# Setting a tile's layers between pieces of the next tile's gram in a DLRM tower kernel

## The chip, the cores and the metric

One core of one Trainium2 chip. The metric is the device time of one execution in microseconds (us), the median of several runs.

## The reference

For each of 512 rows, 26 embedding rows of 128 numbers are fetched by index and put beside a dense vector; all pairs of the 27 vectors are multiplied; the 351 products and the dense vector go through three layers.

```python
e = jnp.stack([tbl_0[ids[:, 0]], tbl_1[ids[:, 1]], ...], axis=1)
all_vecs = jnp.concatenate([dense_proj[:, None, :], sparse_embs], axis=1)
interactions = jnp.einsum('bnd,bmd->bnm', all_vecs, all_vecs)
rows, cols = np.triu_indices(n, k=1)
interact_flat = interactions[:, rows, cols]
z = jnp.concatenate([dense_proj, interact_flat], axis=1)
h = jnp.concatenate([z, r_dense_proj], axis=1)
h = jnp.maximum(h @ W_top1 + b_top1, 0.0)
h = jnp.maximum(h @ W_top2 + b_top2, 0.0)
y = h @ W_top3
```

Everything is float32; W_top1 is 607 x 512, W_top2 512 x 256, W_top3 256 x 1.

## The kernel before

The 512 rows are four tiles of 128. Every engine's program is written out by hand, and an engine does its work strictly in that order; semaphores order the engines against each other.

- Eleven small tables are read whole, and TensorE picks their rows by products with one-hot matrices (`pick`, L290) for all four tiles at once. This is the first half of the time, up to 57 us. The change doesn't touch it.
- The other 15 tables are gathered by GpSimd, one indirect DMA for each table and tile (L256): 60 of them, tile by tile.
- `turn(i)` (L301): TensorE transposes up to four gathered blocks into one of two banks of PSUM; ScalarE or VectorE copies them into `VT` (`copy_turned`, L192). There are 17: 0 to 3 for tile 0, 4 to 7 for tile 1, 8 to 11 for tile 2, 12 to 16 for tile 3. `USERS` is the order in which `turn` and `turn_pairs` take the two banks by turns; each waits until the bank's last user but one was copied away.
- `gram(t, first, end)` (L319): the products of all pairs, 32 groups of four rows, each row a 128x27 by 128x27 product in a quarter of TensorE's columns. A float32 product is two matmuls in the trace, so a gram is 256 matmuls and 256 weight loads. It needs every `turn` of its tile, and, as there is one set of gram banks, all three of VectorE's transposes (`z_ready`) of the tile before.
- `square(t)` (VectorE, L618 and L624): three times, a transpose out of the gram banks into `Z`, then two to four copies that pack `Z` into `packed`.
- `turn_pairs(t, r)` (L346) transposes a packed third, ScalarE copies it to `ZT` (`copy_pairs`, L506), and `layer1_pairs` (L353) multiplies it with the weights, in two halves of four matmuls in the trace. `layer1_dense` (L338) is the dense part, eight matmuls. `layer2` (L366) is sixteen in two halves, `layer3` (L379) four. `relu1` and `relu2` are on ScalarE and VectorE.

TensorE's order around the change: the whole gram of tile 0, then the layers of tile 0, then gram 1 in three pieces of 10, 11 and 11 groups with `layer1_dense(1)` and half of `layer2(0)` between them, then the layers of tile 1, and so on. The four numbers of `PARTS` are the cuts.

Of the kernel before, what the change touches and what calls it, by code (L numbers as in the profile page):

```python
# [13 lines left out]
Q = 32  # L14
# [40 lines left out]
USERS = [0, 1, 2, 3, 4, 5, 6, (0, 0), 7, (0, 1), (0, 2), 8,  # L55
         9, (1, 0), 10, (1, 1), (1, 2), 11,
         (2, 0), 12, (2, 1), (2, 2), 13, 14, 15, 16, (3, 0), (3, 1), (3, 2)]

PARTS = {1: (10, 21), 2: (10, 21), 3: (3,)}
# [20 lines left out]
def build(nc, idx_in, hot_ids_in, denseT_in, tables, rows_on, w1_dense_in_, w1_pair_in_, w2_in_, cols_in_, out):  # L80
# [6 lines left out]
    with ExitStack() as ctx:  # L87
# [173 lines left out]
        def _(pe):  # L261
# [32 lines left out]
            def turn(i):  # L294
                t, a, b = TURNS[i]
                if i == 0:
                    pe.wait_ge(ident_ready, 1)
                wait_bank(pe, i)
                for at in range(a, b):
                    pe.wait_ge(gathered[t % EMBS][at], DMA * (t // EMBS + 1))  # L300
                    last = pe.transpose(turn_ps[:, bank(i), at - a, :], emb[:, t % EMBS, at, :], ident[:])  # L301
                last.then_inc(turned, 1)
# [26 lines left out]
            def layer1_dense(t):  # L329
                if t == 0:  # L330
                    pe.wait_ge(w1_sum_ready, 1)
                    pe.wait_ge(dense_here, DMA)
                    pe.wait_ge(vt_hot, NG - 1)
                else:
                    pe.wait_ge(h1_act, CH * t)
                    pe.wait_ge(h1_dve, CH * t)
                for o in range(C1):
                    pe.matmul(h1_ps[:, o // CH, o % CH, :], w1_dense[:, 0, o * P:(o + 1) * P],  # L338
                              denseT[:, t * P:(t + 1) * P], start=(o % CH == 0), stop=False, skip_group_check=True)
# [58 lines left out]
            layer1_dense(0)  # L398
            gram(0, 0, Q)

            turn(6)
            turn_pairs(0, 0)
            turn(7)
            layer1_pairs(0, 0, 0)
            turn_pairs(0, 1)
            layer1_pairs(0, 0, 1)
            layer1_pairs(0, 1, 0)
            turn_pairs(0, 2)
            layer1_pairs(0, 1, 1)
            turn(8)  # L410
            layer1_pairs(0, 2, 0)
            layer1_pairs(0, 2, 1)
            a, b = PARTS[1]
            gram(1, 0, a)
            layer1_dense(1)
            gram(1, a, b)
            layer2(0, 0)
            turn(9)
            gram(1, b, Q)

            layer2(0, 1)
            turn_pairs(1, 0)
            turn(10)
            layer1_pairs(1, 0, 0)
            layer1_pairs(1, 0, 1)
            turn_pairs(1, 1)
            layer3(0)
            layer1_pairs(1, 1, 0)
            layer1_pairs(1, 1, 1)
            turn_pairs(1, 2)  # L430
            turn(11)
            layer1_pairs(1, 2, 0)
            layer1_pairs(1, 2, 1)
            a, b = PARTS[2]
            gram(2, 0, a)
            layer1_dense(2)
            gram(2, a, b)
            layer2(1, 0)
            gram(2, b, Q)

            layer2(1, 1)
            turn_pairs(2, 0)
            turn(12)
# [7 lines left out]
            turn(13)  # L451
            layer1_pairs(2, 2, 0)
            layer1_pairs(2, 2, 1)
            turn(14)
            layer2(2, 0)
            layer2(2, 1)
            turn(15)
            turn(16)
            a, = PARTS[3]
            gram(3, 0, a)  # L460
            layer3(2)
            layer1_dense(3)
            gram(3, a, Q)
# [17 lines left out]
        def _(act):  # L481
# [43 lines left out]
            def copy_y(t):  # L525
                act.wait_ge(y_done, t + 1)
                act.copy(y[:, t * P:(t + 1) * P], y_ps).then_inc(y_ready, 1)
# [26 lines left out]
            copy_turned(act, act.copy, 6)  # L554
            copy_pairs(0, 0)
            copy_turned(act, act.copy, 7)
            copy_pairs(0, 1)
            copy_pairs(0, 2)
            copy_turned(act, act.copy, 8)
            relu1(0)  # L560
            copy_turned(act, act.copy, 9)

            copy_pairs(1, 0)
            relu2(0)
            copy_turned(act, act.copy, 10)
            copy_pairs(1, 1)
            copy_pairs(1, 2)
            copy_y(0)
            relu1(1)

            copy_pairs(2, 0)
            relu2(1)
            copy_turned(act, act.copy, 12)
            copy_pairs(2, 1)
            copy_pairs(2, 2)
            copy_y(1)
            relu1(2)
            copy_turned(act, act.copy, 14)
# [11 lines left out]
        def _(dve):  # L590
# [22 lines left out]
            def square(t):  # L613
                dve.wait_ge(gram_done, t + 1)
                src = gram_ps[:, :, 0:GB * NV].rearrange("p h (g a) -> p a h g", a=NV)
                for r in range(NR):
                    a0, a1 = RECTS_OF[r][-1][0], RECTS_OF[r][0][1]
                    dve.transpose(Z[:, a0 - 1:a1 - 1, :], src[:, a0:a1]).then_inc(z_ready, 1)  # L618
                    dve.wait_ge(z_ready, NR * t + r + 1)
                    if t >= 1:  # L620
                        dve.wait_ge(zt_done, NR * t)
                    for a0, a1, w, place in RECTS_OF[r]:
                        dst = packed[:, place:place + (a1 - a0) * w].rearrange("p (a n) -> p a n", n=w)
                        last = dve.tensor_copy(dst, Z[:, a0 - 1:a1 - 1, 0:w])  # L624
                    last.then_inc(packed_ready, 1)

# [27 lines left out]
            relu1(0)  # L654
            square(1)
            copy_turned(dve, dve.tensor_copy, 11)
            relu1(1)
            square(2)
            copy_turned(dve, dve.tensor_copy, 13)
# [60 lines left out]
```

## Time and profile before

| | us |
|---|---|
| median of 3 runs | 118.17 (117.72 to 118.47) |
| the profiled execution, its time | 118.14 |
| the profiled execution, its span of instructions | 116.3 |
| TensorE matmuls busy | 102.4 (88% of the span) |
| VectorE, ScalarE, GpSimd busy | 63.2, 39.1, 68.5 |

The span runs from the first to the last instruction; 1.8 us of the time lie around it. A matmul's row begins when it starts and lasts until its modelled end, so matmuls that follow each other overlap, and the distance between starts is the price of one. "issue" is idle time for which the profile shows no semaphore.

### The profile page before, as it was taken

Reading aid. Unit: us, or ns where it says so; the run is one execution under the profiler, and the core shown is the slowest. Engines: PE = TensorE matmul, PEld = TensorE weight load, DVE = VectorE, ACT = ScalarE, POOL = GpSimd, SP = SyncE. Lnnn points to the kernel's source line nnn. Section 1 sums busy time; section 2 is a strip of 40 time slices with the busy share of each in tenths; the row PEclk is TensorE's granted clock in tenths of the full one; section 3 lists DMA queues with packets and bytes.
Section 4 is the critical chain, followed back from the end, with each engine's and each line's share of the span. In section 5 each row is a group of like instructions: output and inputs, shape, how many; then the busy total and the mean of one; then the engine's idle time right before and its main releaser. Section 6 shows DMA issues by size and latency. Waiting matters only on the chain.

```text
span 116.3 us, 3475 instructions
## 1 busy us (share of the span) xinstructions
PE 102.4 (88%) x1516; PEld 81.6 (70%) x1516; DVE 63.2 (54%) x132; ACT 39.1 (34%) x65; POOL 68.5 (59%) x70
## 2 busy tenths in 40 slices
PE   5988989699999999999985899999984999775892
PEld 2434868488888788888864698877873979572880
DVE  0089999999999999995100810081201604208021
ACT  4353394760770940710310540242200424300122
POOL 3378878877777777777677677677677000000000
PEclk9999999999999999999999999999999599999999
DMA  3799887999993111121122212122222100000000
GB/s 79 234 350 362 247 268 258 310 423 397 387 391 110 45 45 48 45 70 48 45 59 59 51 52 66 51 52 61 54 56 62 28 0 0 6 0 6 0 6 0
DMA packets 5543, 14.05 MB, mean 121 GB/s; under 512 B 1620, under 2 KB 2008, under 8 KB 5528
## 3 DMA queue, kind: packets, MB, share of 16 engines
q1 hardware_dynamic: 3320, 9.37, 22.1%
q0 software_dynamic: 1920, 3.94, 12.3%
q10 hardware_dynamic: 288, 0.52, 1.6%
q8 instruction: 12, 0.20, 0.7%
q14 instruction: 3, 0.02, 0.1%
HBM read 13.82 MB, written 0.00 MB: 119 GB/s over the span
## 4 chain that ended last, share of the span: by engine, by line
PE 70%; DVE 14%; issue 8%; DMA 4%; ACT 2%; SPq 0%; DVEq 0%
PE h_ps L290 15%; PE gram_ps L290 14%; PE h_ps L353 11%; PE gram_ps L319 11%; DVE onehot L602 8%; PE tail_ps L366 6%; PE turn_ps L301 5%; DMA ids_all<-in_hot_ids 4%; DVE low L610 3%; PE h_ps L338 3%; PE tail_ps L379 2%; PE turn_ps L346 2%; ACT VT L499 1%; DVE Z L618 1%; PE gram_ps L278 1%
## 5 line engine op out<-in xcount | busy, mean ns | idle before, releaser
L256 POOL DMA_INDIRECT emb<-in_tbl,idx x60 | 67.5, 1125 | 21.0 <-issue 18.0
L602 DVE TENSOR_SCALAR onehot<-ids_all,row 128x1024 fp32r<-128x1024 int16 (+1 forms) x60 | 34.0, 635 | 5.0 <-DMA ids_all<-in_hot_ids 5.0
L290 PE MATMUL h_ps<-onehot,high 128*128 128x512 f32 x44 | 17.3, 393 | 1.1 <-DVE onehot L602 1.1
L618 DVE STREAM_TRANSPOSE Z<-gram_ps 128x192 f32<-128x192 f32 (+1 forms) x12 | 5.6, 465 | 23.4 <-PE gram_ps L319 23.4
L319 PE MATMUL gram_ps<-VT 128*27 128x27 f32 x1024 | 13.0, 193 | 5.7 <-issue 4.3
L290 PE MATMUL gram_ps<-onehot,high 128*128 128x512 f32 x44 | 17.5, 397 | 0.4 <-ACT VT L499 0.4
L290 PE MATMUL gram_ps<-onehot,low 128*128 128x512 f32 x44 | 17.2, 390 | 0.0
L290 PE MATMUL h_ps<-onehot,low 128*128 128x512 f32 x44 | 17.2, 390 | 0.0
L319 PEld LDWEIGHTS gram_ps<-VT 128*27 128x27 f32 x1024 | 10.7, 104 | 8.3 <-issue 6.7
L494 ACT CAST high<-tab 128x1024 fp32r<-128x1024 f32 (+1 forms) x10 | 11.3, 1148 | 15.0 <-PE gram_ps L290 5.6
L353 PE MATMUL h_ps<-ZT,w_pair 128*128 128x128 f32 x96 | 14.6, 295 | 1.4 <-issue 1.4
L353 PEld LDWEIGHTS h_ps<-ZT,w_pair 128*128 128x128 f32 x96 | 12.9, 203 | 3.1 <-ACT ZT L506 1.4
L610 DVE TENSOR_TENSOR low<-tab,high 128x1024 fp32r<-128x1024 f32 (+1 forms) x11 | 14.0, 1306 | 0.0
L192 ACT COPY VT<-turn_ps 128x512 f32<-128x512 f32 (+1 forms) x12 | 7.7, 654 | 11.7 <-PE turn_ps L301 11.3
L506 ACT COPY ZT<-turn_ps 128x128 f32<-128x128 f32 x12 | 3.2, 265 | 24.6 <-PE turn_ps L346 24.5
L290 PEld LDWEIGHTS h_ps<-onehot,high 128*128 128x128 f32 x44 | 8.3, 188 | 3.2 <-issue 1.6
L290 PEld LDWEIGHTS gram_ps<-onehot,high 128*128 128x128 f32 x44 | 8.3, 188 | 2.5 <-ACT VT L499 0.8
L301 PE MATMUL turn_ps<-ident,emb 128*128 128x128 f32 x60 | 9.6, 284 | 0.0
L290 PEld LDWEIGHTS h_ps<-onehot,low 128*128 128x128 f32 x44 | 8.3, 188 | 1.7
L290 PEld LDWEIGHTS gram_ps<-onehot,low 128*128 128x128 f32 x44 | 8.3, 188 | 1.7
L192 DVE COPY VT<-turn_ps 128x512 f32<-128x512 f32 (+3 forms) x5 | 2.7, 560 | 11.9 <-PE turn_ps L301 11.9
L366 PE MATMUL tail_ps<-h,w 128*128 128x128 f32 x64 | 9.0, 290 | 0.1
(38 smaller groups left out, 78.7 us busy)
## 6 DMA issues: line engine op xcount, KB each, us to landing
tab<-in_tbl SPq DMA_DIRECT2D x6, 512.0 KB, 5.5
tab<-in_tbl SPq DMA_DIRECT2D x4, 640.0 KB, 7.1
ids_all<-in_hot_ids SPq DMA_DIRECT2D x4, 256.0 KB, 5.8
emb<-in_tbl,idx POOLq DMA_INDIRECT x60, 2.7
w_pair<-in_w_pair SPq DMA_DIRECT2D x1, 768.0 KB, 9.6
tab<-in_tbl ACTq DMA_DIRECT2D x2, 256.0 KB, 4.1
w_dense<-in_w_dense SPq DMA_DIRECT2D x1, 512.0 KB, 6.8
w<-in_w SPq DMA_DIRECT2D x1, 512.0 KB, 10.7
```

Of the source, the lines that this page charges most:

```text
L192: copy(VT[:, t * P:(t + 1) * P, 1 + a:1 + b], turn_ps[:, bank(i), 0:b - a, :].rearrange("d v b -> d b v")).then_inc(vt_turned[COPIER[i]], 1)
L256: pool.indirect_dma_start(emb[:, t % EMBS, at, :], None, tables[f], bass.IndirectOffsetOnAxis(idx[:, t, f:f + 1], 0)).then_inc(gathered[t ...
L290: last = pe.matmul(hot_ps[g % 2][:, j, :], w, onehot[:, (slots(g) + k) % RING, j, :], start=(part == 0 and k == 0), stop=(part == 1 and k ...
L301: last = pe.transpose(turn_ps[:, bank(i), at - a, :], emb[:, t % EMBS, at, :], ident[:])
L319: last = pe.matmul(gram_ps[j * Q:j * Q + NV, g // GB, c:c + NV], v, v, start=True, stop=True, tile_position=(0, j * Q))
L338: pe.matmul(h1_ps[:, o // CH, o % CH, :], w1_dense[:, 0, o * P:(o + 1) * P], denseT[:, t * P:(t + 1) * P], start=(o % CH == 0), stop=False ...
L353: last = pe.matmul(h1_ps[:, o // CH, o % CH, :], w1_pair[:, r, o * P:(o + 1) * P], ZT[:, r, :], start=False, stop=(r == NR - 1), skip_grou ...
L366: last = pe.matmul(h2_ps[o], w2[:, k, o * P:(o + 1) * P], h1[:, k, :], start=(k == 0), stop=(k == C1 - 1))
L494: act.copy(high[:, h % HIGHS, w], tab[:, h % TABS, w]).then_inc(high_ready, 1)
L602: dve.tensor_scalar(onehot[:, s % RING, 0:len(GROUPS[g]), :], ids_all[:, fs, :], row[:, at + k:at + k + 1], None, ALU.is_equal).then_inc(o ...
L610: dve.tensor_tensor(low[:, h % HIGHS, w], tab[:, h % TABS, w], high[:, h % HIGHS, w].bitcast(F32), ALU.subtract).then_inc(low_ready, 1)
L618: dve.transpose(Z[:, a0 - 1:a1 - 1, :], src[:, a0:a1]).then_inc(z_ready, 1)
```

## The change

- TensorE's order: gram 0 is cut into four pieces with the second half of `layer1_dense(0)` and `turn` 6, 7 and 8 between them. Gram 1 and 2 are cut into eight and seven pieces of four or five groups, and the layers of the tile before are set singly between them; `turn` 9, 12 and 14 are moved ahead of the layers of the tile before, and the other ones as the diff shows. Gram 3 has its cut at 17 in place of 3.
- `layer1_dense` is called by halves, and each half waits for one engine's `relu1`.
- `square(0)` and `square(1)`: VectorE makes all three transposes first and packs after. `square(2)` and `square(3)` stay.
- `USERS` and the orders of ScalarE and VectorE follow: on ScalarE `relu2(1)` and the copy of `turn(14)` now stand ahead of the first `copy_pairs` of tile 2.

```diff
--- before.py
+++ after.py
@@ -52,11 +52,8 @@
 COPIER = [A, A, A, A] + [A, V, A, A] + [A, A, A, V] + [A, V, A, V, V]
 
 
-USERS = [0, 1, 2, 3, 4, 5, 6, (0, 0), 7, (0, 1), (0, 2), 8,
-         9, (1, 0), 10, (1, 1), (1, 2), 11,
-         (2, 0), 12, (2, 1), (2, 2), 13, 14, 15, 16, (3, 0), (3, 1), (3, 2)]
-
-PARTS = {1: (10, 21), 2: (10, 21), 3: (3,)}
+USERS = [0, 1, 2, 3, 4, 5, 6, 7, 8, 9, (0, 0), (0, 1), (0, 2), 10, 11, 12, (1, 0), (1, 1), (1, 2), 13, 14,
+         (2, 0), (2, 1), (2, 2), 15, 16, (3, 0), (3, 1), (3, 2)]
 WARM = 16
 KEEP = 3
 
@@ -326,15 +323,14 @@
                 for _ in range(n):
                     pe.matmul(tail_ps[:, 1].rearrange("p c b -> p (c b)"), warm[:, 0:P], warm[:], start=True, stop=True)
 
-            def layer1_dense(t):
+            def layer1_dense(t, half):
                 if t == 0:
                     pe.wait_ge(w1_sum_ready, 1)
                     pe.wait_ge(dense_here, DMA)
                     pe.wait_ge(vt_hot, NG - 1)
                 else:
-                    pe.wait_ge(h1_act, CH * t)
-                    pe.wait_ge(h1_dve, CH * t)
-                for o in range(C1):
+                    pe.wait_ge([h1_act, h1_dve][half], CH * t)
+                for o in range(half * CH, (half + 1) * CH):
                     pe.matmul(h1_ps[:, o // CH, o % CH, :], w1_dense[:, 0, o * P:(o + 1) * P],
                               denseT[:, t * P:(t + 1) * P], start=(o % CH == 0), stop=False, skip_group_check=True)
 
@@ -395,52 +391,68 @@
             turn(4)
             pick(6)
             turn(5)
-            layer1_dense(0)
-            gram(0, 0, Q)
-
+            layer1_dense(0, 0)
+            gram(0, 0, 10)
+            layer1_dense(0, 1)
             turn(6)
+            gram(0, 10, 23)
+            turn(7)
+            gram(0, 23, 27)
+            turn(8)
+            gram(0, 27, Q)
+
+
+            turn(9)
+            gram(1, 0, 4)
             turn_pairs(0, 0)
-            turn(7)
+            gram(1, 4, 8)
+            turn_pairs(0, 1)
             layer1_pairs(0, 0, 0)
-            turn_pairs(0, 1)
             layer1_pairs(0, 0, 1)
+            gram(1, 8, 12)
+            turn_pairs(0, 2)
             layer1_pairs(0, 1, 0)
-            turn_pairs(0, 2)
             layer1_pairs(0, 1, 1)
-            turn(8)
+            gram(1, 12, 16)
             layer1_pairs(0, 2, 0)
             layer1_pairs(0, 2, 1)
-            a, b = PARTS[1]
-            gram(1, 0, a)
-            layer1_dense(1)
-            gram(1, a, b)
+            gram(1, 16, 20)
+            turn(10)
+            turn(11)
+            gram(1, 20, 24)
             layer2(0, 0)
-            turn(9)
-            gram(1, b, Q)
+            gram(1, 24, 28)
+            layer1_dense(1, 0)
+            layer1_dense(1, 1)
+            gram(1, 28, Q)
 
             layer2(0, 1)
+            turn(12)
+            gram(2, 0, 4)
             turn_pairs(1, 0)
-            turn(10)
+            gram(2, 4, 8)
+            turn_pairs(1, 1)
             layer1_pairs(1, 0, 0)
             layer1_pairs(1, 0, 1)
-            turn_pairs(1, 1)
             layer3(0)
+            gram(2, 8, 12)
+            turn_pairs(1, 2)
             layer1_pairs(1, 1, 0)
             layer1_pairs(1, 1, 1)
-            turn_pairs(1, 2)
-            turn(11)
+            gram(2, 12, 17)
             layer1_pairs(1, 2, 0)
             layer1_pairs(1, 2, 1)
-            a, b = PARTS[2]
-            gram(2, 0, a)
-            layer1_dense(2)
-            gram(2, a, b)
+            gram(2, 17, 22)
+            turn(13)
+            gram(2, 22, 27)
             layer2(1, 0)
-            gram(2, b, Q)
+            layer1_dense(2, 0)
+            layer1_dense(2, 1)
+            gram(2, 27, Q)
 
             layer2(1, 1)
+            turn(14)
             turn_pairs(2, 0)
-            turn(12)
             layer1_pairs(2, 0, 0)
             layer1_pairs(2, 0, 1)
             turn_pairs(2, 1)
@@ -448,19 +460,17 @@
             layer1_pairs(2, 1, 0)
             layer1_pairs(2, 1, 1)
             turn_pairs(2, 2)
-            turn(13)
             layer1_pairs(2, 2, 0)
             layer1_pairs(2, 2, 1)
-            turn(14)
+            turn(15)
             layer2(2, 0)
+            turn(16)
             layer2(2, 1)
-            turn(15)
-            turn(16)
-            a, = PARTS[3]
-            gram(3, 0, a)
+            gram(3, 0, 17)
             layer3(2)
-            layer1_dense(3)
-            gram(3, a, Q)
+            layer1_dense(3, 0)
+            layer1_dense(3, 1)
+            gram(3, 17, Q)
 
             keep_busy(KEEP)
             turn_pairs(3, 0)
@@ -552,30 +562,31 @@
             copy_picked(NG - 1)
 
             copy_turned(act, act.copy, 6)
+            copy_turned(act, act.copy, 7)
+            copy_turned(act, act.copy, 8)
+            copy_turned(act, act.copy, 9)
+
             copy_pairs(0, 0)
-            copy_turned(act, act.copy, 7)
             copy_pairs(0, 1)
             copy_pairs(0, 2)
-            copy_turned(act, act.copy, 8)
             relu1(0)
-            copy_turned(act, act.copy, 9)
-
+            copy_turned(act, act.copy, 10)
+
+            relu2(0)
+            copy_turned(act, act.copy, 12)
             copy_pairs(1, 0)
-            relu2(0)
-            copy_turned(act, act.copy, 10)
             copy_pairs(1, 1)
+            copy_y(0)
             copy_pairs(1, 2)
-            copy_y(0)
             relu1(1)
 
+            relu2(1)
+            copy_turned(act, act.copy, 14)
             copy_pairs(2, 0)
-            relu2(1)
-            copy_turned(act, act.copy, 12)
             copy_pairs(2, 1)
+            copy_y(1)
             copy_pairs(2, 2)
-            copy_y(1)
             relu1(2)
-            copy_turned(act, act.copy, 14)
             relu2(2)
             copy_y(2)
 
@@ -613,9 +624,12 @@
             def square(t):
                 dve.wait_ge(gram_done, t + 1)
                 src = gram_ps[:, :, 0:GB * NV].rearrange("p h (g a) -> p a h g", a=NV)
-                for r in range(NR):
+
+                def unfold(r):
                     a0, a1 = RECTS_OF[r][-1][0], RECTS_OF[r][0][1]
                     dve.transpose(Z[:, a0 - 1:a1 - 1, :], src[:, a0:a1]).then_inc(z_ready, 1)
+
+                def pack(r):
                     dve.wait_ge(z_ready, NR * t + r + 1)
                     if t >= 1:
                         dve.wait_ge(zt_done, NR * t)
@@ -623,6 +637,17 @@
                         dst = packed[:, place:place + (a1 - a0) * w].rearrange("p (a n) -> p a n", n=w)
                         last = dve.tensor_copy(dst, Z[:, a0 - 1:a1 - 1, 0:w])
                     last.then_inc(packed_ready, 1)
+
+                if t + 1 < T - 1:
+
+                    for r in range(NR):
+                        unfold(r)
+                    for r in range(NR):
+                        pack(r)
+                else:
+                    for r in range(NR):
+                        unfold(r)
+                        pack(r)
 
             def relu1(t):
                 dve.wait_ge(h1_done, 2 * t + 2)
@@ -652,11 +677,11 @@
             copy_turned(dve, dve.tensor_copy, 5)
             square(0)
             relu1(0)
+            copy_turned(dve, dve.tensor_copy, 11)
             square(1)
-            copy_turned(dve, dve.tensor_copy, 11)
             relu1(1)
+            copy_turned(dve, dve.tensor_copy, 13)
             square(2)
-            copy_turned(dve, dve.tensor_copy, 13)
             relu1(2)
             copy_turned(dve, dve.tensor_copy, 15)
             copy_turned(dve, dve.tensor_copy, 16)
```

## Rows read from the trace of the kernel before

**Rows 1.** The page: shares of the chain that ended last.

```profile
PE 70%; DVE 14%; issue 8%; DMA 4%; ACT 2%; SPq 0%; DVEq 0%
```

**Rows 2.** TensorE in order of time: start, length, line, count, idle before.

```profile
58.70 3.22 PE L319 MATMUL gram_ps<-VT 128*27 128x27 f32 x227 [0.18 <-ACT VT L499]
...
72.75 1.16 PE L366 MATMUL tail_ps<-h,w 128*128 128x128 f32 x8
73.74 0.60 PE L301 MATMUL turn_ps<-ident,emb 128*128 128x128 f32 x4
...
79.11 1.16 PE L353 MATMUL h_ps<-ZT,w_pair 128*128 128x128 f32 x8
...
81.82 1.10 PE L319 MATMUL gram_ps<-VT 128*27 128x27 f32 x80
82.85 1.16 PE L338 MATMUL h_ps<-denseT,w_dense 128*128 128x128 f32 x8
83.94 0.36 PE L319 MATMUL gram_ps<-VT 128*27 128x27 f32 x23
84.91 0.74 PE L319 MATMUL gram_ps<-VT 128*27 128x27 f32 x65 [0.61 <-issue]
85.58 1.16 PE L366 MATMUL tail_ps<-h,w 128*128 128x128 f32 x8
86.67 0.66 PE L319 MATMUL gram_ps<-VT 128*27 128x27 f32 x54
...
102.12 1.12 PE L319 MATMUL gram_ps<-VT 128*27 128x27 f32 x110
103.87 1.22 PE L319 MATMUL gram_ps<-VT 128*27 128x27 f32 x122 [0.64 <-issue]
```

**Rows 3.** Chain in order of time: start, length, what.

```profile
61.92 1.38 issue
...
87.33 1.69 issue
...
99.44 0.76 DVE VT L192 x2
...
106.69 1.29 issue
```

**Rows 4.** DMA queues, 86 to 88 us: packets, MB, share.

```profile
q8 instruction: 1, 0.02, 3.0%
```

**Rows 5.** The page: matmuls of the gram, busy and mean ns.

```profile
L319 PE MATMUL gram_ps<-VT 128*27 128x27 f32 x1024 | 13.0, 193 | 5.7 <-issue 4.3
```

**Rows 6.** VectorE in order of time, around square(1).

```profile
75.80 0.38 DVE L618 STREAM_TRANSPOSE Z<-gram_ps 128x192 f32<-128x192 f32 x1 [5.84 <-PE gram_ps L319]
76.22 0.37 DVE L624 COPY packed<-Z 128x78 f32<-128x78 f32 x2
...
77.15 0.64 DVE L618 STREAM_TRANSPOSE Z<-gram_ps 128x448 f32<-128x448 f32 x1
```

**Rows 7.** GpSimd in order of time: gathers 49, 50 and 57.

```profile
75.58 0.94 POOL L256 DMA_INDIRECT emb<-in_tbl,idx  x1 [0.30 <-issue]
76.83 0.94 POOL L256 DMA_INDIRECT emb<-in_tbl,idx  x1 [0.30 <-issue]
...
85.58 0.94 POOL L256 DMA_INDIRECT emb<-in_tbl,idx  x1 [0.30 <-issue]
```

**Rows 8.** Line 256, from issue to landing.

```profile
DMA to landing us min/median/max: 2.5/2.7/8.3
```

**Rows 9.** ScalarE in order of time, tile 1.

```profile
77.07 0.27 ACT L506 COPY ZT<-turn_ps 128x128 f32<-128x128 f32 x1 [2.03 <-PE turn_ps L346]
77.23 0.63 ACT L523 ACTIVATE h<-tail_ps,cols 128x128 f32<-128x128 f32 x2
77.74 0.68 ACT L192 COPY VT<-turn_ps 128x512 f32<-128x512 f32 x1
```

**Rows 10.** Busy time and granted clock by stretch.

```profile
90.00:93.40 3.40, 3.40 (x18) 3.30 (x18) 2.02 (x11) 1.45 (x4) 0.26 (x1) 0.50 0.10 24
```

## Prediction

> **What bounds the kernel now.** The page's shares of the last chain come first: TensorE holds 70% of it and "issue" another 8% [rows 1]. The change touches only what follows 57 us, so I read TensorE's rows there in order of time [rows 2] and the chain for what stands between them [rows 3]. Three kinds of loss are to be seen. (a) Gaps put down to nothing: 1.38 at 61.92, 0.61 before 84.91, 1.69 at 87.33, 0.64 before 103.87 and 1.29 at 106.69, together 5.61 us [rows 2, 3]. (b) The clock: from 90.00 to 93.40 the granted share is 0.50, the lower level of 1.2 GHz, right after the two gaps at 84 and 87, with TensorE busy all the time [rows 10]. Half of 3.4 us is 1.7 lost. (c) Waits for others, of which the longest is for VectorE's copies of `turn` 15 and 16 before gram 3, 0.76 [rows 3].
>
> **What the gaps are.** From 84.91 to the gap at 87.33 TensorE runs 65 + 8 + 54 = 127 matmuls, and from 103.87 to the one at 106.69 it runs 122 and five more (four that keep it busy and a `turn_pairs`) [rows 2, 3]. With a weight load for each and one or two semaphore instructions that is 256 instructions both times. Between 86 and 88 us one packet of 0.02 MB passes on the instruction queue [rows 4]. So TensorE's program comes in blocks of 256 instructions, and a gram eats one in half the time that it takes to fetch the next. The ends of two neighbouring gaps give the fetch: 84.91 to 89.02 (87.33 + 1.69) and 103.87 to 107.98 are both 4.11 us. Two other blocks bound it. Counting 128 pairs back from 84.30 leads to about 79.6, inside the layer-1 row of 79.11, so that one took 5.3; the one that starts 227 - 128 = 99 matmuls into gram 0, near 60.0, was there at 63.30, after 3.3. I take 4.1 and keep 3.3 and 5.3. The Trainium skill ("Runtime: NRT & Kernel Launch", section Instruction fetch mechanics) has the same blocks of 256 instructions but calls the cost of crossing into one "mostly hidden"; by that rule nothing would be won here, and the rows of 1.69 and 1.38 us say otherwise.
>
> **Prices for the walk.** A 128x128 matmul: eight of `layer2` take 73.74 - 72.75 = 0.99, so 0.124. The same eight ahead of a gram piece take 86.67 - 85.58 = 1.09 [rows 2]: entering a gram piece costs 0.10. A gram matmul: 122 in 1.22, less 0.19 for the last one's own length [rows 2, 5], is 8.4 ns; gram 0 ran at (3.22 - 0.19)/227 = 13.3 and the 80 of 81.82 at 11.4, so an undisturbed group of four rows costs 0.067. A transpose 0.11 (the row of four lasts 0.60, the last of them 0.27). From a gram's last start to VectorE about 0.25.
>
> **Part by part.**
>
> *Gram 0 and its cuts.* It enters at 58.70 as before, but the half of `layer1_dense(0)` that covered the wait for ScalarE's last copy now comes later. The part sums to 256 x 8.4 ns = 2.15, four entries 0.4, half a dense part 0.50, `turn` 6, 7 and 8 with 11 transposes 1.2, and 0.5 for the slower pace that the two long pieces keep: it ends at 63.4. The block that ran out at 61.92 lasted 8 + 227 matmuls; in the new order as many are done at the end of `turn(8)`, at 63.0, and the fetch brings the next at 60.7 + 3.3 = 64.0. So a stall of 1.1 stays, and the gram ends at 64.5, against 63.7 before; three turns are then done, and one more, `turn(9)`, follows (0.44).
>
> *VectorE's order.* Gram 1 may start once all three transposes are made: 0.38 + 0.37 + 0.64 = 1.39 [rows 6] after 64.8, with the semaphores 66.2. TensorE has only `turn(9)` to do and idles 1.2; before it idled 0.46 there. The packing of the first third is about 0.95 later, and no one waits: four groups of gram 1 (0.37) stand ahead of the first `turn_pairs`.
>
> *Tile 0's layers between gram 1.* From 66.2: eight pieces 2.15 + 0.8 = 2.95, 48 matmuls of layers 5.95, ten transposes 1.1. TensorE would reach `turn(12)` at 76.2. But that turn needs the 49th gather, issued at 75.58 and landing 2.5 to 2.7 later [rows 7, 8]: 78.2. Before, it stood at 90.8, and the gathers bound nothing. The 2 us are idle; they also swallow what this stage can lose.
>
> *Tile 1's layers between gram 2.* From 78.2: seven pieces 2.85, 48 matmuls 5.95, layer 3 0.53, eleven transposes 1.2, small waits 0.2: `turn(14)` at 88.9. The 57th gather is issued at 85.58 and lands at 88.1 to 88.3 [rows 7, 8]: it doesn't bind, by 0.6. No block of 256 in these two stages is walked in less than 4.2 (the five take 4.2, 5.2, 5.3, 4.2 and 4.2), so at a fetch of 4.1 the gaps of 0.61 and 1.69 go, by a margin of 0.1.
>
> *Tile 2's layers, with nothing between.* 40 matmuls 4.96, layer 3 0.53, ten transposes 1.1. ScalarE is new in the way: `relu2(1)` 0.63 and the copy of `turn(14)` 0.68 now stand ahead of the first copy to `ZT`, 0.27 [rows 9]; `turn_pairs(2,0)` is done at 89.5 and `ZT` there at 90.8, so TensorE waits 1.2. The last third has no turn behind which to hide its copy: 0.55. Sum 8.35: gram 3 starts at 97.3. `turn(16)` is copied behind half of `layer2(2)` (0.99 against a copy of about 0.4), so the wait of 0.76 is gone. Before, gram 3 started at 99.44 + 0.76 + 0.14 = 100.34. That is 3.0 earlier.
>
> *The rest* is the same work, with the same two block ends in it (the count differs by two instructions), so its gaps of 0.64 and 1.29 stay: 118.14 - 100.34 = 17.8.
>
> Sum: 97.3 + 17.8 = 115.1. For three blocks with a margin of 0.1 I add 0.3: 115.4. The profiled 118.14 is the median's 118.17, so nothing is shifted.
>
> **A rule against the change.** GpSimd's gathers 49 and 50 start 1.25 us apart while VectorE unfolds and packs [rows 6, 7]: no delay. The Trainium skill ("SBUF — State Buffer", section SBUF: two separate sides) warns that a VectorE copy of fp32 from SBUF to SBUF locks GpSimd out while it writes descriptors. Were it so here, two packings in one run of 1.2 us each would push the gather train, which now binds, by up to 2.4: 117.8.
>
> **The rivals.**
>
> 1. *The clock falls again, late.* The change leaves idle stretches: 1.1 and 1.2 between 63 and 66, 1.2 near 90 in tile 2. Before, 0.61 and 1.69 within 5 us came ahead of the fall [rows 2, 3, 10], while 1.38 and 0.46 near 62 did not. A fall after 66 is swallowed by the 2 us ahead of `turn(12)`; one after 90 costs 1.7 again: 117.1. For it, the new waits on ScalarE; against it, they add to less than before's 2.3.
>
> 2. *The fetch is slower than 4.1, between 4.6 and 5.0.* The blocks of 4.2 us stall by 0.4 to 0.8 each, three of them, of which the first is swallowed: 1 to 1.6 more, 116.2 to 116.8.
>
> 3. *The slower side: every block takes 5.3.* The place is tiles 0 and 1 between 64 and 89 us. Five blocks then take 26.5 in place of 23.1 (4.2 + 5.2 + 5.3 + 4.2 + 4.2, where the idle 2 us are inside), gram 0's stall is unchanged, and with 0.3 for the end: 115.4 + 3.4 + 0.3 = 119.1. It decides from about 5.1 us a block, where the loss equals the 2.8 won. For it is the one block of 5.3; against it, that block ran through stretches where TensorE's own sequencer waited for semaphores, and two others took 4.11.
>
> 4. *It doesn't do what it says.* The cuts also shift which matmuls follow a block's end; should the two gaps around gram 3 go as well, 1.9 more is won: 113.5. The counts speak against it.
>
> **How the numbers follow.** Forecast 0.52; rival 1 0.18; rival 2 0.14; the gathers held up 0.03; rival 3 0.09; rival 4 0.04. The likeliest time is 115.4, its own range 114.4 to 116.4. The range reaches down to 114.2 and up to 118.0, over rivals 1 and 2 and the held gathers, and leaves out rivals 3 and 4. A measurement of this kernel tells about 1% (1.2 us) from no change: below 117.0 lie the forecast, rival 4 and nearly all of rival 2, 0.70; within it rival 1, the gathers and a little of rival 3, 0.22; above 119.4 lies rival 3 where the clock falls beside it (120.8), 0.08.
>
> **What the profile after would show.** No "issue" gap over 0.3 us between 65 and 90; TensorE idle ahead of `turn(12)`, until about 78.2, with the gather as the one waited for; the first layer-1 matmul of tile 2 waiting about 1.2 for ScalarE; gram 3 starting near 97.3; the clock at its upper level after 70. Wrong would be: gaps at every 256th instruction in gram 1 and 2, `turn(12)` reached later than 78.5, or a clock at 0.50 after 90.

## The result, and the profile after

The changed kernel takes 114.28 us (median of four executions, 113.35 to 115.31) against 117.94 for the kernel before on the same chip: 0.967 times as long, interval 0.957 to 0.977. The forecast was 115.4. Executions of one program differ, by 2.0 us here and by up to 4.6 below, in part because in some the clock falls once for 3.4 us (about 1.7 us), so below, medians are compared with medians and profiles with profiles.

The profiled execution took 113.35 (span 111.5), its clock at the upper level throughout. The page's shares of the last chain, which answer to [rows 1], and the gram's matmuls, which answer to [rows 5]:

```profile
POOL 50%; PE 25%; issue 15%; DMA 5%; ACT 2%; DVE 1%; POOLq 0%
L316 PE MATMUL gram_ps<-VT 128*27 128x27 f32 x1024 | 12.7, 192 | 1.8 <-DVE Z L630 1.2
```

The chain now follows the gathers until the 49th has landed, as forecast. "issue" is mostly the 0.30 us between two gathers, not stalls of TensorE: the 4.3 us of "issue" ahead of gram matmuls [rows 5] are gone from the line. TensorE in order of time, start, length, line, count and idle before, answers to [rows 2]:

```profile
58.19 1.12 PE L316 MATMUL gram_ps<-VT 128*27 128x27 f32 x80 [0.61 <-ACT VT L509]
...
63.10 0.38 PE L298 MATMUL turn_ps<-ident,emb 128*128 128x128 f32 x2 [0.43 <-issue]
...
65.73 0.42 PE L316 MATMUL gram_ps<-VT 128*27 128x27 f32 x32 [1.20 <-DVE Z L630]
66.08 0.33 PE L342 MATMUL turn_ps<-ident,packed 128*128 128x128 f32 x1
...
72.64 0.33 PE L298 MATMUL turn_ps<-ident,emb 128*128 128x128 f32 x1 [0.49 <-DMA emb<-in_tbl,idx]
...
77.12 0.90 PE L298 MATMUL turn_ps<-ident,emb 128*128 128x128 f32 x4
...
88.51 0.60 PE L298 MATMUL turn_ps<-ident,emb 128*128 128x128 f32 x4
...
90.08 1.16 PE L349 MATMUL h_ps<-ZT,w_pair 128*128 128x128 f32 x8 [0.85 <-ACT ZT L516]
...
93.43 1.16 PE L349 MATMUL h_ps<-ZT,w_pair 128*128 128x128 f32 x8 [0.35 <-ACT ZT L516]
...
96.75 1.31 PE L316 MATMUL gram_ps<-VT 128*27 128x27 f32 x134
...
99.94 0.38 PE L334 MATMUL h_ps<-denseT,w_dense 128*128 128x128 f32 x1 [0.49 <-issue]
100.25 1.20 PE L316 MATMUL gram_ps<-VT 128*27 128x27 f32 x120
...
103.08 0.71 PE L349 MATMUL h_ps<-ZT,w_pair 128*128 128x128 f32 x4
```

Of the five gaps put down to nothing [rows 2, 3] two are left, 0.43 and 0.49. None lies between 65 and 90 us, and none follows gram 3: its `layer1_pairs` begins at 103.08 with no wait shown. In their place stand 1.20 for VectorE, 0.49 for a gather, 0.85 and 0.35 for ScalarE. The chain in order of time shows the 49th gather, which answers to [rows 7, 8], holding `turn(12)`:

```profile
75.08 2.57 DMA emb<-in_tbl,idx
77.65 0.04 issue
77.69 0.33 PE turn_ps L298
```

VectorE unfolds three thirds, then packs them (answers to [rows 6]):

```profile
64.50 1.18 DVE L630 STREAM_TRANSPOSE Z<-gram_ps 128x192 f32<-128x192 f32 x3 [6.64 <-PE gram_ps L316]
65.60 0.95 DVE L638 COPY packed<-Z 128x78 f32<-128x78 f32 x8
```

ScalarE has `relu2(1)` and the copy of `turn(14)` ahead of the first copy to `ZT` (answers to [rows 9]):

```profile
88.72 0.62 ACT L533 ACTIVATE h<-tail_ps,cols 128x128 f32<-128x128 f32 x2 [4.88 <-PE tail_ps L362]
89.23 0.65 ACT L189 COPY VT<-turn_ps 128x512 f32<-128x512 f32 x1
89.75 0.28 ACT L516 COPY ZT<-turn_ps 128x128 f32<-128x128 f32 x1
```

The stretch of [rows 10], where the granted clock was 0.50 (the seventh value of the row, behind the busy times of the five engines), now has 1.00:

```profile
90.00:93.40 3.40, 3.00 (x22) 2.32 (x22) 0.38 (x4) 0.81 (x4) 0.00 (x0) 1.00 0.07 19
```

### The profile page after: what moved, and what is told of

Read it like the earlier page. It is cut to its first block, busy times and chain, and to the rows that moved or that the text cites. A ratio compares the mean times of both kernels' runs of the same rounds, so it can differ in the third digit from the quotient of the medians.

```text
span 111.5 us, 3473 instructions
## 1 busy us (share of the span) xinstructions
PE 101.0 (91%) x1516; PEld 79.9 (72%) x1516; DVE 62.3 (56%) x132; ACT 39.4 (35%) x65; POOL 68.6 (61%) x70
## 4 chain that ended last, share of the span: by engine, by line
POOL 50%; PE 25%; issue 15%; DMA 5%; ACT 2%; DVE 1%; POOLq 0%
POOL emb L253 50%; PE h_ps L349 9%; PE tail_ps L362 5%; PE gram_ps L316 5%; DMA idx<-in_idx 3%; DMA emb<-in_tbl,idx 2%; PE h_ps L334 2%; PE tail_ps L375 2%; PE turn_ps L342 1%; PE turn_ps L298 1%; ACT ZT L516 1%; ACT h L533 1%; DVE Z L630 0%; POOLq L84 0%; DVE packed L638 0%
## 5 line engine op out<-in xcount | busy, mean ns | idle before, releaser
L349 PE MATMUL h_ps<-ZT,w_pair 128*128 128x128 f32 x96 | 13.6, 285 | 1.3 <-ACT ZT L516 1.2
L630 DVE STREAM_TRANSPOSE Z<-gram_ps 128x192 f32<-128x192 f32 (+1 forms) x12 | 5.1, 454 | 17.2 <-PE gram_ps L316 17.2
L349 PEld LDWEIGHTS h_ps<-ZT,w_pair 128*128 128x128 f32 x96 | 11.9, 192 | 2.8 <-ACT ZT L516 2.4
L659 DVE TENSOR_SCALAR h<-h_ps,cols 128x128 f32<-128x128 f32 x8 | 2.4, 347 | 16.5 <-PE h_ps L349 16.5
L298 PEld LDWEIGHTS turn_ps<-ident,emb 128*128 128x128 f32 x60 | 7.0, 140 | 2.4 <-DMA emb<-in_tbl,idx 1.0
```

Source lines behind the costliest of these rows:

```text
L349: last = pe.matmul(h1_ps[:, o // CH, o % CH, :], w1_pair[:, r, o * P:(o + 1) * P], ZT[:, r, :], start=False, stop=(r == NR - 1), skip_grou ...
L659: dve.tensor_scalar(h1[:, o, :], h1_ps[:, 1, o - CH, :], cols[:, o:o + 1], 0.0, ALU.add, ALU.max).then_inc(h1_dve, 1)
```

## The experiments

The kernel before, run beside them, took 116.7 to 117.7 (medians).

**The same kernel again, twice each way.** The changed kernel, unchanged:

> The changed kernel as it is, for a second profile of it. Theory (each block of 256 TensorE instructions has a fetch that lasts 3 to 4 us and varies): the stalls stand at the same instruction counts, on the second half of turn(8) and near the end of layer1_dense(3), of 0.3 to 1.0 us each; the one after gram 3, which the first profile lacks, may come back with up to 1.0 us. Rival (the missing stall belongs to the new order): it is missing again, and the two others are within 0.1 us of 0.43 and 0.49. Time 113.3 to 115.3 by either.

It took 113.26 (112.73 to 115.01, five executions) against 117.3. In the profiled one, at 114.86, a gap after gram 3 came back with 0.31, and the clock fell at 66.4, right after 0.43 and 1.20 us of idle near 63 and 65, which accounts for most of the 1.5 us that it took more than the first:

```profile
66.40:69.80 3.40, 3.40 (x83) 2.90 (x74) 0.43 (x5) 0.53 (x2) 2.54 (x3) 0.51 0.23 61
```

So rival 1's clock fall exists, but early. No gather was waited for there, since TensorE came late itself. Is the gain only the clock fall that the first profile of the kernel before had? Two later profiles answer that, the kernel before and the changed one, each at the upper clock throughout:

> The kernel before, unchanged, for a second profile. Forecast's theory (a block of 256 instructions takes 4.1 us to fetch, always): the two stalls around gram 3 are again near 0.64 and 1.29 us, and the blocks that end at them are again 3.4 and 4.11 us long. Other theory (the wait is made of a part that is the same each time, about 2.4 us from the instruction packet's start to TensorE's next instruction, and of a part before the packet that differs between executions, 0.6 to 1.7 near gram 3): the stall after gram 3 lies anywhere between 0.2 and 1.3, and packet to instruction is again 2.2 to 2.8 at each stall.

> The changed kernel, unchanged, for a third profile. Forecast's theory: 0.64 inside layer1_dense(3) and 1.29 after gram 3, as in the kernel before. Other theory: 0.4 to 0.6 inside layer1_dense(3); after gram 3 between 0 and 0.5, since the two earlier profiles had 0 and 0.31; packet to instruction 2.2 to 2.9 us at each stall.

They took 116.63 and 113.32, spans 114.8 and 111.5. TensorE's waits after 57 us, in total, times and the longest, of the kernel before and then of the changed one:

```profile
PE gram_ps L319 <- issue: 4.5, 4, 1.2
PE h_ps L353 <- issue: 1.1, 1, 1.1
PE turn_ps L346 <- DVE packed L624: 0.9, 3, 0.4
PE gram_ps L319 <- DVE VT L192: 0.8, 1, 0.8
PE gram_ps L319 <- ACT VT L499: 0.2, 1, 0.2
```

```profile
PE h_ps L349 <- ACT ZT L516: 1.2, 2, 0.9
PE turn_ps L298 <- issue: 0.9, 1, 0.9
PE gram_ps L316 <- DVE Z L630: 0.9, 1, 0.9
PE gram_ps L316 <- ACT VT L509: 0.6, 1, 0.6
PE h_ps L334 <- issue: 0.5, 1, 0.5
PE tail_ps L375 <- ACT h L533: 0.5, 1, 0.5
PE turn_ps L298 <- DMA emb<-in_tbl,idx: 0.3, 1, 0.3
PE turn_ps L342 <- DVE packed L638: 0.2, 1, 0.2
```

With no clock fall in either, the change still wins 3.3 us. "issue" falls from 5.6 to 1.4, which is 4.2, and the waits for `packed` and for the copy ahead of gram 3 fall by 1.5; new waits for ScalarE ahead of layer 1 (1.2), for `Z` (0.9) and for a gather (0.3) and a longer one for ScalarE's copy ahead of gram 0 (0.6, before 0.2) take 2.8 back: 4.2 + 1.5 - 2.8 = 2.9. The other 0.3 to 0.4 was there when gram 0 started (57.99 and 58.33), before anything that the change touches could save time. In this pair, fewer stalls are the gain. The stalls' sizes are not fixed: the kernel before had 1.10, 1.14, 1.18 and 1.11 where [rows 2, 3] had 0.61, 1.69, 0.64 and 1.29.

**Are they ends of blocks of 256?** 64 more TensorE instructions ahead of gram 0 shift every end. In the kernel before:

```diff
-            keep_busy(WARM)
+            for _ in range(WARM):
+                for half in range(2):
+                    pe.matmul(tail_ps[:, 1].rearrange("p c b -> p (c b)")[:, 0:256], warm[:, 0:P], warm[:, 0:256], ...)
...
             turn(0)
+            for _ in range(16):
+                pe.matmul(tail_ps[:, 1, 0, 0:1], warm[:, 0:P], warm[:, 0:1], start=True, stop=True)
```

> The kernel before, with 64 more TensorE instructions ahead of gram 0: each warm-up matmul of 512 columns in two of 256, and 16 matmuls of one column where TensorE waits for a one-hot anyway. Nothing of the part after 57 us is changed. Theory (blocks of 256 instructions): every long gap comes 64 instructions earlier, so the one inside gram 0 after 195 of its matmuls in place of 227, the one in gram 2's second piece moves out of it, and the one after gram 3 into gram 3's end. Rival (the gaps belong to places in the program, or to the gathers): 227 again. The time stays within 1 us of before, either sign.

```profile
58.75 2.96 PE L319 MATMUL gram_ps<-VT 128*27 128x27 f32 x195 [0.18 <-ACT VT L504]
62.91 0.71 PE L319 MATMUL gram_ps<-VT 128*27 128x27 f32 x61 [1.21 <-issue]
...
72.86 0.38 PE L319 MATMUL gram_ps<-VT 128*27 128x27 f32 x26 [0.51 <-issue]
...
76.35 1.05 PE L366 MATMUL tail_ps<-h,w 128*128 128x128 f32 x7 [0.41 <-issue]
...
103.00 0.40 PE L319 MATMUL gram_ps<-VT 128*27 128x27 f32 x26 [1.96 <-issue]
```

Gram 0 now breaks after 195 matmuls, not 227: 32 pairs earlier. The stalls of gram 2 are gone and new ones stand elsewhere, all a multiple of 256 instructions apart (weight loads, matmuls and semaphore instructions counted in the trace); one is even inside `layer2`. At 117.4 (116.7 to 120.34, five executions) the time is the kernel before's, though gram 3 now starts at 97.34, against 98.56 in before_again: what the shift won in gram 2 it lost again in gram 3, where the 1.96 came with a clock fall right behind it (0.50 from 104.7 to 108.1). In the changed kernel, the same edit:

> The changed kernel with 64 more TensorE instructions ahead of gram 0, so that every block ends 64 instructions earlier in the program. Theory of blocks: the stalls move. The one on turn(8) goes into gram 0 or vanishes; near gram 3 one block of 256 lies inside the gram with only eight dense matmuls in it, walked in about 2.2 us, so at 3.2 to 3.9 us a fetch it stalls 1.0 to 1.7 inside the second part of gram 3 in place of 0.5 and 0 to 0.3; the time is 0.5 to 1.3 above the changed kernel's (113.3 to 114.3), about 114.5. Rival (a stall needs a gram piece of over a hundred matmuls with nothing else, wherever the blocks end): the same places and the same time as the changed kernel.

```profile
63.80 0.41 PE L316 MATMUL gram_ps<-VT 128*27 128x27 f32 x29 [0.93 <-issue]
...
100.12 0.33 PE L316 MATMUL gram_ps<-VT 128*27 128x27 f32 x19 [2.15 <-issue]
...
104.13 0.52 PE L316 MATMUL gram_ps<-VT 128*27 128x27 f32 x25 [0.23 <-issue]
```

Grams 1 and 2 stay without a stall in this placement of the ends too, but gram 3, which the change leaves nearly whole, stalls 2.15 in place of 0.5 to 0.6, and the clock falls right after it (0.50 from 101.1 to 104.5). It took 117.62 (115.67 to 120.31, four executions, too few for an interval), against 117.71 before: more than was expected. The profiled 116.64 is 3.3 above the changed kernel's. All of that is lost behind the start of gram 3, which comes at 96.82, as in the changed kernel (96.75). With the ends 64 instructions earlier the change thus gains nothing that these runs can tell: 117.62 against 117.4 in the medians, 116.64 against 116.7 in the profiles, of which each has one clock fall; the 0.5 us won up to gram 3 (96.82 against 97.34) is lost behind it. So the gain of 3.3 to 4 us holds for the place where the block ends happen to lie, and the code doesn't set that on purpose.

**Which part carries the gain?** Gram 2 of the changed kernel set in three pieces behind tile 1's layers, all else kept (cut to its core):

```diff
-            gram(2, 0, 4)
             turn_pairs(1, 0)
-            gram(2, 4, 8)
...
+            gram(2, 0, 10)
             layer1_dense(2, 0)
             layer1_dense(2, 1)
+            gram(2, 10, 21)
             turn(13)
             layer2(1, 0)
+            gram(2, 21, Q)
```

> The changed kernel with gram 2 set as before, in three pieces behind tile 1's layers; gram 0, gram 1, VectorE's order and all turns stay. Theory (a gram in long pieces eats its blocks of 256 instructions faster than they are fetched): one or two gaps of 0.5 to 2 us come back between 80 and 88; with the packing now late for the first turn_pairs (0.9) the time is 2 to 3.5 us longer, and more where the clock falls. Rival (the pieces of four rows change nothing but the hiding of waits): no gap, and 1.3 us longer for those waits.

```profile
77.70 1.16 PE L349 MATMUL h_ps<-ZT,w_pair 128*128 128x128 f32 x8 [0.35 <-ACT ZT L512]
81.04 1.16 PE L349 MATMUL h_ps<-ZT,w_pair 128*128 128x128 f32 x8 [0.35 <-ACT ZT L512]
88.95 0.56 PE L316 MATMUL gram_ps<-VT 128*27 128x27 f32 x42 [0.89 <-issue]
```

116.21 (115.23 to 118.45), 0.998 of the kernel before (0.993 to 1.003): nearly the whole gain is gone with this one cut. Its profile, at 115.24, is 1.9 above the changed kernel's. A stall of 0.89 is back, and as much again in waits for `packed` (0.26) and for ScalarE's copies to `ZT` (twice 0.35), which the gram pieces had covered. So in tile 1 the pieces are worth about as much by hiding waits, which was the rival, as by hiding the fetch. The cuts of gram 0 undone:

```diff
             layer1_dense(0, 0)
-            gram(0, 0, 10)
             layer1_dense(0, 1)
+            gram(0, 0, Q)
             turn(6)
-            gram(0, 10, 23)
             turn(7)
-            gram(0, 23, 27)
             turn(8)
-            gram(0, 27, Q)
```

> The changed kernel with gram 0 in one piece, layer1_dense(0) whole ahead of it and turn(6), turn(7), turn(8) behind it. Theory (TensorE waits for gathers at turn(11) and turn(12), so what gram 0 loses is swallowed): the gap inside gram 0 is again 1.4, gram 1 starts about 0.3 to 1 later, the waits at turn(11) and turn(12) shrink by as much, and the time is within 0.4 us. Rival (the cuts of gram 0 carry a part of the gain): 1 us longer.

113.57 (113.08 to 115.19), 0.972 (0.962 to 0.982). Gram 0 stalls 1.10, and the gathers swallow it: these cuts carry next to nothing.

**VectorE's order alone.** In the kernel before, the new order (three times `unfold`, then three times `pack`), and in the changed kernel the old one (`if t + 1 < T - 1:` made `if False:`):

> The kernel before with only VectorE's part of the change. Nothing needs the unfolding early there, and the first packed third comes 0.95 us later, for which TensorE waits. Theory: the waits ahead of turn_pairs(0, 0) and turn_pairs(1, 0), 0.46 and 0.20 in the profile before, become 1.4 and 1.1; 1.0 to 1.9 us longer (a longer wait gives the fetch of a block time, which takes back a part). Rival (TensorE's gaps of instruction fetch swallow it): within 0.5.

> The changed kernel with VectorE's old order, each third unfolded and packed by turns. The last third is then unfolded 0.65 us later (2.05 after the start in place of 1.39). Theory (in tile 0 the wait of 0.5 for a gather ahead of turn(11) and that ahead of turn(12) swallow it; in tile 1 gram 2 starts later, as gather and unfolding both bind there): TensorE idles 1.9 in place of 1.2 ahead of gram 1, and gram 2 starts 0.5 to 0.7 later; time 0.4 to 0.7 us longer. Rival (VectorE's order is what the change lives by, both stages pay): 1.3 us longer. Rival 2 (the gathers alone bind): no difference.

Alone it gains nothing: 118.42 (116.21 to 120.34), 1.006 (0.998 to 1.014), which is no difference beyond the noise. The first `turn_pairs` now waits 1.29 and 0.84 us for `packed`, 1.5 more in all, but in its profile "issue" shrank from 5.6 to 3.7, and that took 116.27: the rival, that the fetch gaps swallow the wait, fits. Undone in the changed kernel, it costs more than was expected, 115.93 (115.53 to 116.2) against 113.26:

```profile
66.86 0.42 PE L316 MATMUL gram_ps<-VT 128*27 128x27 f32 x32 [1.93 <-DVE Z L630]
...
80.23 0.42 PE L316 MATMUL gram_ps<-VT 128*27 128x27 f32 x32 [0.65 <-DVE Z L630]
```

The waits explain some 1.4 of the 2.7. Behind the idle 1.93 the clock was at 0.50 from 68.4 to 71.8, and three of its four executions had a mean clock of 0.985, as one with such a fall has. So the new order of VectorE pays only together with the new order of TensorE.

**Do the gathers bind?** Two ways of earlier gathers. Leaving out gathers 46 and 47:

```diff
                 for at in range(a, b):
+                    if t == T - 1 and at < 2:
+                        continue
```

> The changed kernel without gathers 46 and 47 (tile 3 takes tile 0's rows for its first two gathered tables, so its outputs differ); gathers 48 to 60 come 2.5 us earlier. Theory (at turn(12) the gather and VectorE's unfolding end within 0.3 us of each other): turn(12) starts at once after layer2(0), gram 2 starts 0.1 to 0.3 earlier, the time falls by 0.1 to 0.4. Rival (gathers are the bound from turn(12) to turn(14)): gram 2 and all behind it 0.8 or more earlier.

114.77 (114.31 to 115.24), no gain, and inconclusive: in its profile the whole train ran late (the 45th at 71.82 against 70.09) and TensorE waited 1.61, 0.40 and 0.74 for gathers ahead of `turn(12)`. Leaving out 16 and 17 (`if t == 1 and at < 2`), with tile 1 taking those rows from tile 0, in the changed kernel and in the kernel before:

> The changed kernel without gathers 16 and 17 (tile 1 takes tile 0's rows for its first two gathered tables, so its outputs differ), so that all gathers behind them start 2.5 us earlier. So far the start of the 45th gather stood at 69.0 to 71.8 us in six profiles, and TensorE waited for gathers from 0 to 2.8 us. Theory (the gathers bind the changed kernel in turn(9), turn(11) and turn(12)): no wait for a gather is left, the slower runs of the changed kernel at full clock (114.2, 114.4) vanish; time 0.5 to 1.2 us below its median. Rival (what binds there is VectorE's unfolding, the gathers only by chance): within 0.3 of it.

> The kernel before with the same two gathers left out (its outputs of tile 1 differ too). Theory: the gathers land 9 us and more ahead of their turns there, so nothing changes, within 0.5 us of the kernel before at the same clock. Rival (a gather disturbs TensorE's short gaps inside a gram, so fewer of them help): 0.3 to 0.6 us faster.

The changed kernel took 112.68 (112.05 to 113.83), 0.965 (0.958 to 0.973), no gather waited for: some 0.6 below its own 113.26, from another chip. The kernel before took 116.35, 0.986 (0.978 to 0.994) of itself beside it. The two gains don't differ by more than the noise, so this doesn't show that the gathers bind only the changed kernel; its traces do, with waits of 0.3 to 0.5 and a held `turn(12)` in two of the three, and none in the third.

**ScalarE's waits near 90.** `turn(14)` behind `turn_pairs(2, 0)`, `turn(15)` behind `turn_pairs(2, 2)`, and on ScalarE:

```diff
+            copy_pairs(2, 0)
             relu2(1)
             copy_turned(act, act.copy, 14)
-            copy_pairs(2, 0)
```

> The changed kernel with three moves in tile 2's layers: turn(14) behind turn_pairs(2, 0) in place of ahead of it, ScalarE's copy_pairs(2, 0) ahead of relu2(1) and of the copy of turn(14), and turn(15) between turn_pairs(2, 2) and its layer-1 matmuls. Theory (TensorE's two waits for ZT, 0.85 and 0.35 in the profile after, are ScalarE's order and a missing cover): the first falls to 0.1 or less and the second to 0.2, minus 0.3 for a turn_pairs that now waits for VectorE's packing; gram 3 starts 0.6 earlier and the time falls by 0.6. Rival (gather 57, landing near 88.7, binds there): no change beyond 0.2.

112.75 (111.81 to 114.31), 0.966 (0.958 to 0.973): the lowest of the mendings, though 0.5 below the changed kernel's 113.26 is less than the noise. The waits of 0.85 and 0.35 are gone from its trace, which took 114.31 all the same, since TensorE waited 1.7 us for gathers that ran late in that execution (the 49th issued at 76.58, not 75.08). I would keep this version.

**Filling the idle stretch near 65.** `keep_busy(4)`, four matmuls on zeros, behind `turn(9)`, alone and with the edit above:

> The changed kernel with four matmuls of 128x512 on zeros between turn(9) and gram 1, where TensorE waits 1.2 us for VectorE's unfolding (each costs 0.23 us). Theory (the clock falls to its lower level after the idle time between 62.9 and 66 us, in about a third of the executions, and such an execution takes 1.6 us more): with 0.3 us left of that idle time no execution falls near 66 us; the granted clock is 1.00 in all, and the spread of the times shrinks to 112.7 to 114.4. The fastest time stays. Rival (the fall has nothing to do with that idle time): a third of the executions again at 0.985.

> The moves in tile 2 (0.6 us less) and the four matmuls ahead of gram 1 together. Theory: both add up, median 112.4, no execution at a clock of 0.985, 4.3% below the kernel before. Rival (the earlier gram 3 takes time from the fetch of its block, so a stall gives half of it back): 112.9.

115.29 (114.02 to 116.56), 0.982 (0.972 to 0.991), and 113.29 (112.9 to 114.49), 0.973 (0.966 to 0.980). Both missed. The idle time was filled, yet the time rose by 2.0 and 0.5. The eight instructions shifted the block ends, and the stalls around gram 3 grew: 0.84 in `layer1_dense(3)`, and a wait for `packed` behind it of 0.87 where 0.23 is usual:

```profile
99.88 0.82 PE L334 MATMUL h_ps<-denseT,w_dense 128*128 128x128 f32 x5 [0.84 <-issue]
...
103.46 0.30 PE L342 MATMUL turn_ps<-ident,packed 128*128 128x128 f32 x1 [0.87 <-DVE packed L639]
```

The second stands at a block end as well, 256 instructions behind the first, so its wait is a fetch, whatever the row says. Against 0.5 and 0.23 in the changed kernel that is 1.0 us, which covers the 1.1 between the two profiles (114.47 and 113.35); the rest of the 2.0 between the medians I can't place. Whether the filled idle time prevents clock falls isn't shown: none came near 66 in the profile, and one of the six executions had a mean clock of 0.985.

## Why the prediction was nearly right, and where it failed

*The stalls are block ends, and cutting grams hides them: right.* before_phase moved them, after_phase kept grams 1 and 2 free of them, after_gram2 brought one back. *That this is the gain: right for this placement of the ends only,* as after_phase shows, and in gram 2 in part by hidden waits. The Trainium skill ("Runtime: NRT & Kernel Launch", section Instruction fetch mechanics) calls a crossing "mostly hidden" because instructions issue slower than the memory fills. Here a gram issues a load and a matmul in 8.4 ns together, and the stalls reached 2.15 us.

*Gram 0:* a stall of 1.1 at `turn(8)`; it was 0.43, 0.43 and 0.90. *VectorE:* TensorE waits 1.2; it did (1.20, 1.20, 0.90). *The 49th gather holds `turn(12)`:* it landed at 77.65, not 78.2. TensorE came at 77.12, not 76.2, so the idle was some 0.8 with the 0.49 ahead of `turn(11)`, not 2. It came late because I priced only the entry into a gram piece: a piece of four groups took 0.35 (66.08 - 65.73), its matmuls 0.27 of it, a `turn_pairs` between two pieces takes 0.26 and not 0.11, and eight layer matmuls 1.09 and not 0.99. So a piece costs its 0.10 at entry and about as much again when TensorE leaves it. *`turn(14)` at 88.9:* 88.51. *ScalarE, 1.2 and 0.55:* 0.85 and 0.35. *Gram 3 at 97.3:* 96.75, of which 0.5 was there at gram 0 already (58.19, not 58.70). The change has no part in that: the last `pick` matmul started at 56.30 and not 56.80, and gram 0 follows it by 1.9 us in every profile of either kernel (58.33 in before_again). The gathers ran 0.5 earlier too, the 49th at 75.08 and not 75.58. Measured from gram 0, gram 3 came at 38.56 us, and 38.6 was forecast: its parts erred, as above, but cancelled. *The clock:* no fall in this profile; one at 66.4 in another.

*The step that failed is "the rest": "the same two block ends in it ..., so its gaps of 0.64 and 1.29 stay: 17.8".* It took 113.35 - 96.75 = 16.6, the gaps being 0.49 and none: 3.19 to the first end where it had been 3.53, 3.31 on to the second where it had been 4.11, and 10.1 behind it, where it had been 10.2. The mis-sized term is the fetch: 4.1 us taken as a constant from two ends of one execution that agreed. The trace shows two parts in it. The packet on the instruction queue for the end at 99.94 starts between 97.5 and 97.7, those for the two ends of the kernel before at 89.02 and 107.98 between 86.6 and 86.8, and 105.5 and 105.7. The window of each, of the changed kernel:

```profile
q8 instruction: 1, 0.02, 27.4%
```

and of the kernel before, for 89.02 and for 107.98:

```profile
q8 instruction: 1, 0.02, 29.6%
q8 instruction: 1, 0.02, 29.1%
```

From packet to TensorE's next instruction it is 2.2 to 2.5 each time, and 2.2 to 2.9 in all profiles here. What varies is how long after the last crossing the packet leaves: 0.6 us for 99.94, 1.8 and 1.7 for 89.02 and 107.98, and up to 3.9 (after_gram2). So the block that ends after gram 3 took 4.11, 3.83, 3.29 and 3.84 in four profiles of the kernel before's order there (before, before_again, before_early, before_unfold) and 3.31, 3.84 and 3.56 in three of the changed kernel. The two sets overlap, so the 0.8 us won there were mostly chance of the profiled execution. That no gap at all was left has a second cause, the change's: the ends lie ahead of the last dense matmul now and not behind it, so the block's own work is about 3.3 and no longer 2.9 (an estimate, 103.24 - 99.94 in the changed kernel, and 106.21 - 103.87 before with the 0.51 that lies between that last wide matmul and layer 1 in the changed one), and more of the fetch is covered. The 0.34 of the first end did repeat: gram 3's start to that end took 3.53, 4.08, 3.53 and 3.54 in the same four profiles and 3.19, 3.24 and 3.30 in the three; why it is shorter stays open. What delays the packet stays open; the gathers don't for the end at 107.98, since the last was issued at 89.32.

Sum of the misses: 0.55 before gram 3, 1.2 behind it, and the 0.3 for thin margins that nothing asked for make 115.4 - 113.35 = 2.05. Of that 0.5 is the earlier first half and about 0.8 the fetch, both chance; against the median, 114.28, the forecast was 1.1 too high. The rivals: 4 named that the gaps around gram 3 might go (113.5, chance 0.04), and is what the profile shows; the chance was too small, since my own working held a fetch of 3.3 beside those of 4.1. Rival 1 happened early and not in the profiled execution. Rival 3's 5.3 us for every block is refuted: in the changed kernel blocks walked in 4.09 and 4.50 us passed without a stall. A single one so late does occur: the stall of 1.10 in before_again ended a block of 5.85.

## What to carry to other kernels

Where one engine issues hundreds of tiny instructions in a run, look for gaps put down to nothing that stand 256 instructions apart, and set longer work of the same engine between pieces of that run: the changed kernel's blocks of over 4 us showed no stall, though one of the kernel before, walked in 4.75 us (85.01 - 79.16 - 1.10), did. Do it for every such run: the one left nearly whole here, gram 3, can take the gain back. Count the entry and the exit of each piece, and what the new order releases (here VectorE's unpacking, ScalarE's copies, the gathers). Any edit that adds instructions moves all later block ends, so profile it before its gain or loss is put down to the edit itself, try a kernel and its rival with the ends shifted as well, and take a duration that looks constant from more than one execution.

## What the runs showed beyond what was expected

- The fetch of a block of 256 TensorE instructions, where it stalled the engine: 2.2 to 2.9 us from packet to the next instruction. The packet left between 0.2 us before the last crossing (60.24, for the stall that ended at 63.10 in the changed kernel) and 3.9 us after it (after_gram2).
- Every fall of the clock between 57 us and the end of TensorE's work came soon after idle time of TensorE and lasted 3.4 us at 0.50: after 0.61 and 1.69 [rows 2, 3, 10], after 0.43 and 1.20, after 1.93, after 2.15, after 1.96 (before_phase). Like gaps stayed without one in other executions (before_again, 1.10 and 1.14; the changed kernel's first profile, 0.43 and 1.20).
- The start of the 45th gather varies from 68.95 to 71.82 us between executions, through gathers of up to 5.93 us in the first half; after 55 us they come 1.25 us apart, save for six in all profiles, at 1.27 to 1.34. Each of these six was issued while VectorE was packing and at most 0.3 us before it was done: in after_same the one of 79.18 took 1.04, not 0.94, and the packing ran from 78.48 to 79.41. Others issued as late took the usual 0.94 (66.34 in the changed kernel's first profile), as did all that were issued earlier in a packing. The Trainium skill ("SBUF — State Buffer", section SBUF: two separate sides) warns of a lock between such copies and GpSimd's descriptors. If the six show it, it costs at most 0.1 us a gather here and not the 1.2 us a packing that the prediction priced.
